# A fused conv-block and token-routing kernel: where VectorE searches for the places of the maxima

## The chip, the cores and the metric

The kernel runs on one core of a Trainium2 chip. The metric is the device time of one execution in microseconds; three executions of the kernel before took 1468.45 to 1473.43 us, with a median of 1470.79 us. The engines are called PE (TensorE matmul; PEld is its weight load), DVE (VectorE), ACT (ScalarE), POOL (GpSimd) and SP (SyncE, which issues the DMAs here).

## What is computed

A metaformer layer over x of shape (4, 128, 128, 128), read as tokens of 128 channels. The conv block runs first, then a mixture of experts in which each of 64 experts picks its 8 best tokens of a sequence.

```python
t = _ln(t); y1 = _ln(t)
t = t + (sigmoid(y1) * y1) @ W_out.T            # the attention's sum
y2 = _ln(t); wht = y2 @ W_whiten.T
k = square(relu(wht @ W_key.T)); kv = k @ W_value.T
t = t + sigmoid(wht @ W_recep.T) * kv
...
logits = _ln_t(t) @ gate_w.T + gate_b           # 64 experts
vals, idx = top_k(softmax over tokens, 8)       # per expert
out = experts(gathered tokens), added back at idx
```

## The kernel before

The tokens are cut into 64 units of 1024 tokens (a tile is 128 x 8 x 128, tokens on the partitions). One software pipeline runs over the units: in step i every engine works on several units at once, on unit i for the key and value products, on i+1 (called e) for the third layernorm and its transposition, on i+2 (f) for the attention's sum, on i+3 (a) and i+4 (d) for the first layernorms, on i-1 (b) for the end of the block, and on i-2 (c) for the logits and their maxima. Each engine executes its own list in the order written in its `step`, and waits on semaphores; nothing reorders the work at run time. The steps i = 5 to 32 and 33 to 56 run in loops of four unrolled steps; the others are written out. The experts follow behind the last step.

Names used below, with their lines:

- DVE, in the order of a step: z2 (L623, third layernorm's scaling of t1, of unit e), x1 (L648), the statistics stats3 (L617), y2_lo (L658), stats0 and stats1 (L617), z3 (L623), silu (L632), a transposition (L680), the maximum of 512 logits by eights (L684) and its negation (L686), rk (L692), t1 = t0 + attention (L699, two halves, the last half first), stats2 of t1 (L617), max_index (L703: MATCH_VALUE_LOAD and FIND_INDEX8), z0 (L709, eight instructions, first layernorm of unit d).
- POOL, in the order of a step: t0 (L380, then L383, from z0), the small layernorm arithmetic ln3 and ln1 (L355, L357, L359 for the reciprocal square root "rstd", L362), the residual t1 + x (L394), ln0, ln2 (L355, L359), and the two copies of the eight maxima and their places (L407, L408).
- ACT: relu and square of the four key chunks (L470, L475), y2_hi (L502), y1 (L511), tanh (L517), the logits (L523), the gate (L530), the exponential (L539), z1 (L479).
- PE: key and value products (L893, L908), transpositions (L883), the logits (L948), the attention (L967).

What waits for what around max_index: t1 waits for the residual of the unit before it, since that reads t1's old contents, and for the attention's matmuls, half by half. ln2 on POOL waits for stats2, z2 waits for ln2's rstd, t0 waits for z0. x1 and t1 read the PSUM tile `misc`, which PE, ACT and DVE use in turn; PE's transposition of z2 into it waits for x1. The places that max_index writes are read by POOL's copy L408; ACT's next logits (L523) wait until max_index has read the old ones.

Of the kernel before, what the change touches and what calls it, by code (L numbers as in the profile page):

```python
# [60 lines left out]
def metaformer_kernel(nc, x, cst, wff, outs):  # L61
    ctx = ExitStack()
    with ctx:
        def sb(name, shape, dt=F32):
            return ctx.enter_context(nc.sbuf_tensor(name, shape, dt))

        def sem(name):
            return ctx.enter_context(nc.semaphore(name))
# [43 lines left out]
        lg = sb("logits", [P, HALF])  # L112
# [8 lines left out]
        mx = sb("unit_max8", [P, 2, TOPK])  # L121
        mi = sb("unit_index8", [P, 2, TOPK], U32)
# [57 lines left out]
        def added(q, k):  # L180
# [30 lines left out]
        max_ready, index_ready, neg_ready, exp_ready, cand_kept = (  # L211
            sem("max_ready"), sem("index_ready"), sem("neg_ready"), sem("exp_ready"), sem("cand_kept"))
# [10 lines left out]
        def at(u, d):  # L223
            return (u[0] + d, u[1])
# [4 lines left out]
        def real(u):  # L229
            return u[1] is not None or 0 <= u[0] < UNITS  # L230

        def wait(eng, s, u, per=1, k=None):

            v = per * u[0] + (per if k is None else k)
            if u[1] is not None:
                eng.wait_ge(s, u[1] * (UNROLL * per) + v)
            elif v > 0:
                eng.wait_ge(s, v)

        def wait_dma(eng, s, u, n, each=1):  # L240

            v = 16 * each * (u[0] // n + 1)
            if u[1] is not None:
                eng.wait_ge(s, u[1] * (16 * each * UNROLL // n) + v)
            elif v > 0:
                eng.wait_ge(s, v)
# [358 lines left out]
        def _(dve):  # L605
            ts, tt, stt = nc.vector.tensor_scalar, nc.vector.tensor_tensor, nc.vector.scalar_tensor_tensor

            def half(t, h):
                return t[:, h * (GROUPS // 2):(h + 1) * (GROUPS // 2), :]

            def stats(n, src, source_ready=None, halves=(0, 1)):

                for k, h in enumerate(halves):
                    if source_ready:
                        source_ready(k + 1)
                    for g in range(h * GROUPS // 2, (h + 1) * GROUPS // 2, 2):
                        last = nc.vector.bn_stats(st[n][:, g:g + 2, :].rearrange("p a s -> p (a s)"), pair(src, g))  # L617
                last.then_inc(stats_ready[n], 1)

            def scale_rows(n, dst, src, u):  # L620

                wait(dve, ln_steps[n], u, LN_STEPS[n])
                tt(dst, src, rstd[n][:, :, None].to_broadcast([P, GROUPS, P]),  # L623
                   ALU.mult).then_inc(z_ready[n], 1)

            def flat(t):
                return t.rearrange("p g c -> p (g c)")

            def silu(f):

                wait(dve, tanh_ready, f)
                stt(out=sl, in0=sl, scalar=1.0, in1=y1, op0=ALU.add, op1=ALU.mult).then_inc(silu_ready, 1)  # L632

            def step(i):
                d, a, f, e, b, c = at(i, 4), at(i, 3), at(i, 2), at(i, 1), at(i, -1), at(i, -2)
                if real(f) and not real(e):

                    silu(f)
                if real(e):

                    wait(dve, z2_turned, at(e, -1))
                    scale_rows(2, z2, t1[:, :, :], e)
                if real(b):

                    wait(dve, rk_turned, b)
                    wait_dma(dve, x1_stored[b[0] % 2], at(b, -2), 2)
                    for h in range(2):
                        tt(flat(half(x1[:, b[0] % 2, :, :], h)), flat(half(res[:, b[0] % 2, :, :], h)),  # L648
                           ms[:, h * HALF:(h + 1) * HALF], ALU.add).then_inc(x1_ready, 1)
                if real(b):  # L650
                    stats(3, x1[:, b[0] % 2, :, :], lambda k: wait(dve, x1_ready, b, 2, k))
                if real(e):

                    wait(dve, recep_done, at(e, -2), 2)
                    for h in range(2):
                        wait(dve, y2_ready, e, 2, h + 1)
                        w = slice(h * HALF, (h + 1) * HALF)
                        tt(y2_lo[:, e[0] % 2, w], ms[:, w], y2_hi[:, e[0] % 2, w].bitcast(F32),  # L658
                           ALU.subtract).then_inc(y2_lo_ready, 1)
                if real(d):  # L660
                    wait(dve, z_ready[0], at(d, -1))
                    wait_dma(dve, x_loaded[d[0] % 4], d, 4)
                    stats(0, xt[:, d[0] % 4, :, :])
                if real(a):
                    wait(dve, t0_steps, a, 2)
                    stats(1, t0[:, a[0] % 2, :, :])
                if real(b):
                    scale_rows(3, z3, x1[:, b[0] % 2, :, :], b)
                if real(f) and real(e):
                    silu(f)  # L670
                if real(c):


                    wait(dve, cand_kept, at(c, -2), 2)
                    wait(dve, exp_ready, at(c, -2))
                    wait(dve, lg_ready, c)
                if real(b):
                    wait(dve, z_ready[3], b)
                    wait_dma(dve, tn_loaded[(b[0] - 1) % 2], at(b, -1), 2)
                    nc.vector.transpose(z3_cut[:, :].rearrange("p (j g r) -> p g j r", j=BLOCKS, r=32),  # L680
                                        z3.rearrange("p g (j r) -> p g j r", r=32)).then_inc(z3_blocked, 1)
                if real(c):

                    nc.vector.max(mx[:, c[0] % 2, :], lg[:, :]).then_inc(max_ready, 1)  # L684
                    wait(dve, max_ready, c)
                    ts(neg[:, c[0] % 2:c[0] % 2 + 1], mx[:, c[0] % 2, 0:1], -1.0, None, ALU.mult).then_inc(neg_ready, 1)  # L686
                if real(i):

                    wait(dve, value_done, i, CHUNKS)
                    wait(dve, recep_ready, i, 2)  # L690
                    wait(dve, rk_turned, at(i, -1))
                    stt(out=rk, in0=gate_r, scalar=1.0, in1=kv[:, :], op0=ALU.add,  # L692
                        op1=ALU.mult).then_inc(rk_ready, 1)
                if real(f):

                    wait(dve, res_ready, at(f, -1))
                    for n, h in enumerate((1, 0)):
                        wait(dve, att_done, f, 2, n + 1)
                        tt(flat(half(t1[:, :, :], h)), flat(half(t0[:, f[0] % 2, :, :], h)),  # L699
                           ms[:, h * HALF:(h + 1) * HALF], ALU.add).then_inc(t1_ready, 1)  # L700
                    stats(2, t1, lambda k: wait(dve, t1_ready, f, 2, k), (1, 0))
                if real(c):
                    nc.vector.max_index(mi[:, c[0] % 2, :], mx[:, c[0] % 2, :], lg[:, :]).then_inc(index_ready, 1)  # L703
                if real(d):

                    wait(dve, ln_steps[0], d, LN_STEPS[0])
                    wait(dve, t0_steps, a, 2)
                    for g in range(GROUPS):
                        last = ts(z0[:, g, :], xt[:, d[0] % 4, g, :], st[0][:, g, 1:2],  # L709
                                  rstd[0][:, g:g + 1], ALU.subtract, ALU.mult)  # L710
                    last.then_inc(z_ready[0], 1)
# [67 lines left out]
            def pool_picked(q):  # L779
# [7 lines left out]
                for k in range(TOPK):  # L787
# [8 lines left out]
                    if k % 2:  # L796
                        then(last)
                tt(pooled[:, q, 0, :], pooled[:, q, 0, :], pooled[:, q, 1, :], ALU.add).then_inc(pooling, 1)

            run_steps(dve, step, {1 - AHEAD: split_weights, UNITS - 3: lambda: find(0), UNITS - 2: lambda: locate(0),  # L800
                                  UNITS - 1: lambda: softmax(0), UNITS: lambda: picked_stats(0)})
            find(1)
# [302 lines left out]
```

## Time and profile before

| what | us |
|---|---|
| median of three runs | 1470.79 |
| the profiled execution | 1469.61 |
| its span, first to last instruction | 1467.8 |
| DVE busy in the span | 1262.3 |
| POOL busy | 1178.7 |
| ACT busy | 1144.8 |
| PE busy (modelled) | 1354.2 |

The granted clock of TensorE was 0.976 of full speed over the span. Busy time says how much work an engine has, not what sets the time: all four engines are busy for 78% to 92% of the span and wait for each other in every step. A timeline row gives the start and the duration of an instruction in us from the span's start; the bracket at its end is the idle time of its engine just before it and what is taken to have ended it.

### The profile page before, as it was taken

How to read it: one execution, taken by the hardware profiler on the slowest of the kernel's cores; microseconds unless marked ns; L12 is line 12 of the kernel's file. 1: busy time of each engine (PE TensorE's matmuls, PEld its weight loads, DVE VectorE, ACT ScalarE, POOL GpSimd, SP SyncE). 2: the span in 40 equal slices, each digit the busy share in tenths (PEclk: the TensorE clock that was granted, in tenths of full speed). 3: DMA queues.
4: the chain of work that ended last, by engine and by line, in shares of the span. 5: the costliest groups of instructions: out<-in, count | busy, mean ns of one | idle time of the engine just before them, and what ended most of it. 6: DMA issues, size and time to landing. Idle time of an engine off the chain costs nothing.

```text
span 1467.8 us, 23218 instructions
## 1 busy us (share of the span) xinstructions
PE 1354.2 (92%) x6552; PEld 885.6 (60%) x6552; DVE 1262.3 (86%) x2688; ACT 1144.8 (78%) x1651; POOL 1178.7 (80%) x1012
## 2 busy tenths in 40 slices
PE   3889999999999999999999999999999999991692
PEld 2656666666666666666666666666666666650362
DVE  4699999999999999999999999999999999876551
ACT  3679888889888888888888988888988888861220
POOL 6788889988888998888998888998888899633204
PEclk9999999999999999999999999999999999995797
DMA  2163323233333233332323332323333223227670
GB/s 86 34 239 116 115 94 106 89 113 114 114 100 100 92 108 114 114 110 90 101 100 115 114 114 96 100 89 114 114 114 100 100 93 118 77 91 256 258 329 29
DMA packets 70332, 171.49 MB, mean 117 GB/s; under 512 B 8208, under 2 KB 40976, under 8 KB 66064
## 3 DMA queue, kind: packets, MB, share of 16 engines
q1 hardware_dynamic: 69264, 168.85, 33.5%
q0 software_dynamic: 1024, 2.10, 0.5%
q8 instruction: 21, 0.34, 0.1%
q14 instruction: 23, 0.19, 0.0%
HBM read 102.76 MB, written 68.16 MB: 116 GB/s over the span
## 4 chain that ended last, share of the span: by engine, by line
PE 75%; DVE 16%; POOL 3%; issue 3%; DMA 1%; ACT 1%; SPq 0%; DVEq 0%; POOLq 0%
PE kv L908 24%; PE key L893 18%; PE misc L883 11%; PE misc L967 8%; PE misc L893 6%; PE misc L948 5%; DVE work L709 4%; DVE work L623 3%; DVE stats L617 3%; DVE t_tok L699 2%; DVE unit_index L703 1%; DVE x_tok L648 1%; PE key L1031 1%; PE misc L1031 1%; PE kv L1007 1%
## 5 line engine op out<-in xcount | busy, mean ns | idle before, releaser
L908 PE MATMUL kv<-hidden,constants 128*128 128x512 f32 x1024 | 498.0, 599 | 2.1 <-ACT hidden L475 2.1
L359 POOL TENSOR_TENSOR rstd<-var,minus_half 128x8 f32<-128x8 f32 x256 | 425.5, 1662 | 15.0
L470 ACT ACTIVATE hidden<-key,bias_key_recep 128x1024 f32<-128x1024 f32 x256 | 282.9, 1105 | 66.9 <-PE key L893 65.0
L908 PEld LDWEIGHTS kv<-hidden,constants 128*128 128x128 f32 x1024 | 180.3, 189 | 166.3 <-issue 113.5
L475 ACT ACTIVATE hidden<-hidden 128x1024 f32<-128x1024 f32 x256 | 271.2, 1059 | 8.1
L380 POOL TENSOR_TENSOR work<-work,g_b_twice 128x1024 f32<-128x1024 f32 x64 | 202.3, 3162 | 33.4 <-DVE work L709 33.3
L893 PE MATMUL key<-y_chan_hi,w_key_recep_hi 128*128 128x512 f32 x512 | 218.5, 427 | 0.0
L479 ACT ACTIVATE z_tok<-t_tok,shift,rstd 128x128 f32<-128x128 f32 x512 | 208.9, 479 | 7.5 <-POOL shift L362 7.5
L893 PE MATMUL key<-y_chan_lo,w_key_recep_hi 128*128 128x512 f32 x512 | 201.5, 394 | 0.0
L893 PE MATMUL key<-y_chan_hi,w_key_recep_lo 128*128 128x512 f32 x512 | 200.3, 391 | 0.0
L355 POOL TENSOR_TENSOR var<-stats,eps_of_sums 128x8 f32<-128x8 f32 x256 | 110.0, 430 | 111.0 <-DVE stats L617 106.6
L617 DVE BATCH_NORM_STATS2 stats<-x_tok 128x6 f32<-128x256 f32 x512 | 183.4, 420 | 2.0 <-DMA x_tok<-x_dram 2.0
L617 DVE BATCH_NORM_STATS2 stats<-t_tok 128x6 f32<-128x256 f32 x512 | 181.2, 417 | 4.2 <-POOL t_tok L383 4.2
L883 PEld LDWEIGHTS misc<-ident,work 128*128 128x128 f32 x1024 | 114.4, 141 | 112.4 <-DVE work L623 56.4
L883 PE MATMUL misc<-ident,work 128*128 128x128 f32 x1024 | 142.6, 279 | 20.5 <-DVE work L623 7.9
L383 POOL TENSOR_TENSOR t_tok<-work,g_b_twice 128x1024 f32<-128x1024 f32 x64 | 155.1, 2423 | 5.0
L394 POOL TENSOR_TENSOR residual_tok<-t_tok,x_tok 128x1024 f32<-128x1024 f32 x64 | 151.9, 2374 | 0.0
L699 DVE TENSOR_TENSOR t_tok<-t_tok,misc 128x512 f32<-128x512 f32 x128 | 82.6, 684 | 71.6 <-PE misc L967 41.1
L709 DVE TENSOR_SCALAR work<-x_tok,stats,rstd 128x128 f32<-128x128 f32 x512 | 137.2, 344 | 7.3 <-POOL rstd L359 7.3
L530 ACT ACTIVATE work<-misc,bias_key_recep 128x512 f32<-128x512 f32 x128 | 87.6, 689 | 66.3 <-PE misc L893 66.1
L967 PEld LDWEIGHTS misc<-constants,work 128*128 128x128 f32 x1024 | 127.2, 196 | 10.8 <-DVE work L632 5.9
L967 PE MATMUL misc<-constants,work 128*128 128x128 f32 x1024 | 128.1, 279 | 4.8 <-DVE work L632 4.8
(168 smaller groups left out, 2131.7 us busy)
## 6 DMA issues: line engine op xcount, KB each, us to landing
x_tok<-x_dram SPq DMA_DIRECT2D x64, 512.0 KB, 4.0
out_dram<-x_tok SPq DMA_DIRECT2D x64, 512.0 KB, 2.7
z_parked_rows<-z_blocks SPq DMA_DIRECT2D x256, 128.0 KB, 3.5
work<-z_parked_rows SPq DMA_DIRECT2D x64, 512.0 KB, 3.2
expert_weights<-wff_dram SPq DMA_DIRECT2D x16, 1024.0 KB, 9.4
work<-wff_dram SPq DMA_DIRECT2D x8, 1024.0 KB, 13.0
hidden<-wff_dram SPq DMA_DIRECT2D x4, 1024.0 KB, 8.7
x_tok<-wff_dram SPq DMA_DIRECT2D x4, 1024.0 KB, 11.2
```

Source lines behind the costliest of these rows:

```text
L359: tt(out=rs, in0=var, in1=g_half[:, :], op=ALU.pow).then_inc(s, 1)
L380: nc.gpsimd.tensor_tensor(out=z0, in0=z0, in1=gb0[:, 0:1, :].to_broadcast([P, GROUPS, P]), op=ALU.mult).then_inc(t0_steps, 1)
L383: nc.gpsimd.tensor_tensor(out=t0[:, a[0] % 2, :, :], in0=z0, in1=gb0[:, 1:2, :].to_broadcast([P, GROUPS, P]), op=ALU.add).then_inc(t0_step ...
L470: nc.scalar.activation(hid[:, ch, :], kps[ch % 2][:, :], ACT.Relu, bias=bias_kr[:, ch:ch + 1]).then_inc(relu_done, 1)
L475: nc.scalar.activation(hid[:, ch, :], hid[:, ch, :], ACT.Square).then_inc(sq_done, 1)
L479: last = nc.scalar.activation(z1[:, g, :], t0[:, u[0] % 2, g, :], ACT.Identity, bias=shift1[:, g:g + 1], scale=rstd[1][:, g:g + 1])
L617: last = nc.vector.bn_stats(st[n][:, g:g + 2, :].rearrange("p a s -> p (a s)"), pair(src, g))
L709: last = ts(z0[:, g, :], xt[:, d[0] % 4, g, :], st[0][:, g, 1:2], rstd[0][:, g:g + 1], ALU.subtract, ALU.mult)
L883: last = turn(ms[:, g * P:(g + 1) * P], src(g), ident[:, :])
L893: last = mm(dst[:, h * HALF:(h + 1) * HALF], wt[:, w:w + P], y[:, i[0] % 2, h * HALF:(h + 1) * HALF], start=(n == 0), stop=(n == 2))
L908: last = mm(kv[:, h * HALF:(h + 1) * HALF], col("w_value")[:, ch * P:(ch + 1) * P], hid[:, ch, h * HALF:(h + 1) * HALF], start=(ch == 0), ...
L967: last = mm(ms[:, g * P:(g + 1) * P], sl[:, g * P:(g + 1) * P], col("w_out"), start=True, stop=True)
```

## The change

max_index is issued directly behind rk and ahead of the attention's sum t1, instead of behind stats2. It carries its semaphore along. No instruction is added or removed, and no wait is added: it stands behind the same DVE instructions that produced its inputs.

```diff
                     stt(out=rk, in0=gate_r, scalar=1.0, in1=kv[:, :], op0=ALU.add,
                         op1=ALU.mult).then_inc(rk_ready, 1)
+                if real(c):
+                    nc.vector.max_index(mi[:, c[0] % 2, :], mx[:, c[0] % 2, :], lg[:, :]).then_inc(index_ready, 1)
                 if real(f):
 
                     wait(dve, res_ready, at(f, -1))
...
                     stats(2, t1, lambda k: wait(dve, t1_ready, f, 2, k), (1, 0))
-                if real(c):
-                    nc.vector.max_index(mi[:, c[0] % 2, :], mx[:, c[0] % 2, :], lg[:, :]).then_inc(index_ready, 1)
                 if real(d):
```

## Rows read from the trace of the kernel before

**Rows 1.** Page, the chain that ended last: shares of the span by engine
```profile
PE 75%; DVE 16%; POOL 3%; issue 3%; DMA 1%; ACT 1%; SPq 0%; DVEq 0%; POOLq 0%
```

**Rows 2.** Waits of DVE: total us, times, longest us
```profile
DVE t_tok L699 <- PE misc L967: 41.1, 38, 1.2
DVE t_tok L699 <- POOL residual_tok L394: 30.3, 27, 2.4
```

**Rows 3.** Groups of DVE by form: count, busy us, mean ns, idle before
```profile
L703 DVE FIND_INDEX8 unit_index<-unit_max,logits 128x8 uint32<-128x512 f32 x64 | 44.0, 687 | 0.0
```

**Rows 4.** Timeline of DVE in one step (start us, us)
```profile
710.74 1.28 DVE L699 TENSOR_TENSOR t_tok<-t_tok,misc 128x512 f32<-128x512 f32 x2 [1.14 <-PE misc L967]
...
713.28 0.07 DVE L703 MATCH_VALUE_LOAD unit_index<-unit_max,logits 128x8 f32 x1
...
713.94 2.14 DVE L709 TENSOR_SCALAR work<-x_tok,stats,rstd 128x128 f32<-128x128 f32 x8
716.01 1.21 DVE L623 TENSOR_TENSOR work<-t_tok,rstd 128x1024 f32<-128x1024 f32 x1
```

**Rows 5.** Timeline of POOL in the same step
```profile
708.24 2.38 POOL L394 TENSOR_TENSOR residual_tok<-t_tok,x_tok 128x1024 f32<-128x1024 f32 x1
...
713.72 1.71 POOL L359 TENSOR_TENSOR rstd<-var,minus_half 128x8 f32<-128x8 f32 x1
...
715.44 0.26 POOL L408 CAST cand_index<-unit_index 128x8 uint32 x1
...
716.26 3.19 POOL L380 TENSOR_TENSOR work<-work,g_b_twice 128x1024 f32<-128x1024 f32 x1 [0.57 <-DVE work L709]
```

**Rows 6.** Timeline of PE in the same step: the attention's sixteen matmuls
```profile
708.76 1.95 PE L967 MATMUL misc<-constants,work 128*128 128x128 f32 x16
```

**Rows 7.** Timeline: t1 of the first and the last affected step
```profile
113.29 1.28 DVE L699 TENSOR_TENSOR t_tok<-t_tok,misc 128x512 f32<-128x512 f32 x2 [0.96 <-POOL residual_tok L394]
...
1267.88 1.29 DVE L699 TENSOR_TENSOR t_tok<-t_tok,misc 128x512 f32<-128x512 f32 x2 [0.80 <-POOL residual_tok L394]
```

**Rows 8.** Timeline of ACT and DVE later in the step of rows 4
```profile
718.07 1.06 ACT L475 ACTIVATE hidden<-hidden 128x1024 f32<-128x1024 f32 x1
...
719.32 1.09 ACT L502 ACTIVATE y_chan_hi<-misc 128x512 fp32r<-128x512 f32 x2 [0.19 <-PE misc L883]
...
719.95 1.29 DVE L658 TENSOR_TENSOR y_chan_lo<-misc,y_chan_hi 128x512 fp32r<-128x512 f32 x2 [0.16 <-ACT y_chan_hi L502]
...
720.55 1.11 ACT L470 ACTIVATE hidden<-key,bias_key_recep 128x1024 f32<-128x1024 f32 x1
...
723.96 1.06 ACT L517 ACTIVATE work<-work 128x1024 f32<-128x1024 f32 x1
...
725.05 1.23 DVE L632 SCALAR_TENSOR_TENSOR work<-work 128x1024 f32<-128x1024 f32 x1
```

**Rows 9.** Timeline of a start-up step, which has no max_index and no copies yet
```profile
91.81 1.29 DVE L699 TENSOR_TENSOR t_tok<-t_tok,misc 128x512 f32<-128x512 f32 x2 [1.89 <-POOL residual_tok L394]
...
94.83 1.70 POOL L359 TENSOR_TENSOR rstd<-var,minus_half 128x8 f32<-128x8 f32 x1
...
96.57 2.36 POOL L380 TENSOR_TENSOR work<-work,g_b_twice 128x1024 f32<-128x1024 f32 x1
96.64 3.37 DVE L623 TENSOR_TENSOR work<-t_tok,rstd 128x1024 f32<-128x1024 f32 x1
```

**Rows 10.** Timeline of a late step, which has copies but no z0 and no t0
```profile
1270.87 1.65 POOL L359 TENSOR_TENSOR rstd<-var,minus_half 128x8 f32<-128x8 f32 x1
1272.47 0.19 POOL L407 COPY cand_values<-unit_max 128x8 f32<-128x8 f32 x1
1272.60 0.19 POOL L408 CAST cand_index<-unit_index 128x8 f32<-128x8 uint32 x1
1272.62 1.25 DVE L623 TENSOR_TENSOR work<-t_tok,rstd 128x1024 f32<-128x1024 f32 x1 [1.45 <-POOL rstd L359]
```

**Rows 11.** Timeline: z3 of DVE arriving between two short instructions of POOL
```profile
1261.30 0.20 POOL L355 TENSOR_TENSOR var<-stats,eps_of_sums 128x8 f32<-128x8 f32 x1
...
1261.36 1.22 DVE L623 TENSOR_TENSOR work<-x_tok,rstd 128x1024 f32<-128x1024 f32 x1 [0.46 <-POOL rstd L359]
...
1261.46 1.19 POOL L357 TENSOR_TENSOR neg_mean<-zeros,stats 128x8 f32<-128x8 f32 x1
```

## The prediction, made before the changed kernel was run

> **What bounds the kernel now.** I read the chain of waits on the page first, then the waits of DVE, then the timeline of one step on each engine. The chain gives PE three quarters of the span [rows 1], and a reader who stops there would say that a DVE instruction can't matter. But the chain is built from the waits that the profile infers, and one of these repeats in every step: DVE idles ahead of t1, 38 times put down to PE's attention matmuls and 27 times to POOL's residual, with the same length of about 1.1 us [rows 2, 4]. Two releasers that change places with equal waits are nearly tied, and the timeline says which counts. t1 starts at 710.74; POOL's residual ended at 708.24 + 2.38 = 710.62 [rows 4, 5]. The sixteen attention matmuls run from 708.76 to 710.71, so the first half, all that t1's first instruction needs, was done near 709.75 [rows 6]. So t1 follows POOL's residual, by 0.12 us, and PE had 0.9 us to spare there.
>
> From this a ring follows that never rests: residual (POOL), t1, stats2, max_index, z0 and z2 (DVE), then x1, the transposition of z2 (PE), y2_hi and the last relu and square (ACT), tanh, silu (DVE), and again POOL's ln1 and residual. max_index sits in it, and it sits right behind a place where DVE idles 1.14 us. The ring's period is 19.91 us: t1 starts at 113.29 and 58 steps later at 1267.88 [rows 7], (1267.88 - 113.29) / 58.
>
> **The change part by part.** Removed behind stats2: from the start of MATCH_VALUE_LOAD at 713.28 to the start of z0 at 713.94 are 0.66 us per step [rows 4]; FIND_INDEX8 itself takes 0.687 us and idles nowhere [rows 3]. Added behind rk: the same 0.66 us, inside the idle 1.14 us that ends with the residual. 0.48 us of cover remain, so I cost the addition at nothing; without that cover it would cost up to 0.66 per step and the change would be neutral. No DMA and no wait moves along. max_index passes two waits of t1, and nobody waits longer for it: its readers, POOL's copies, come after ln2's rstd as before, and ACT's next logits come a whole stage later.
>
> z0 then starts 0.66 earlier and ends at 715.42 instead of 716.08. Who uses that? z2 is next on DVE, but it needs ln2's rstd, which hangs on stats2 and doesn't move: it ends at 713.72 + 1.71 = 715.43 [rows 5]. The lag from that end to z2 is seen where z2 waits for nothing else: 94.83 + 1.70 = 96.53 to 96.64, and 1270.87 + 1.65 = 1272.52 to 1272.62, so 0.10 [rows 9, 10]. z2 starts at 715.53 or 715.54 instead of 716.01: 0.47 earlier, not 0.66. That is the most that the ring can gain per step, and POOL's idle 0.57 ahead of t0 [rows 5] goes for the same reason.
>
> What is late next? x1 and PE's transposition follow z2 directly, so all that hangs on them moves 0.47 too. But y2_hi, which ACT copies out of that transposition, stands behind the square of chunk 2, which ends at 718.07 + 1.06 = 719.13, and y2_hi starts at 719.32: only 0.19 is free there [rows 8]. The square belongs to a second ring, of ACT and PE alone, from the last relu (720.55) through y1, the logits, the gate and key products, back to that square. Both rings touch: y2_hi frees y2_lo, y2_lo leads on DVE to silu, silu leads through POOL to t1. I count the round trip through both, in one step's times relative to t1 = 0 (710.74): last relu at 9.81 - 0.47 = 9.34; from it to the end of the next square of chunk 2, 719.13 + 19.91 - 720.55 = 18.49; y2_hi to y2_lo 719.95 - 719.32 = 0.63; y2_lo to silu 725.05 - 719.95 = 5.10; silu to the next t1, 710.74 + 19.91 - 725.05 = 5.60 [rows 4, 7, 8]. The sum, 39.16, spans two steps: 19.58 each, a gain of 0.33. Two small things in it are slack: neighbours on one engine overlap (z0 ends at 716.08, z2 starts at 716.01 [rows 4]; I allow the same 0.07 for y2_hi behind its square), and silu starts 0.03 behind tanh's end at 725.02 [rows 8], so it waited for tanh and not for DVE. I take 0.07 for both together, half of which counts per step: a gain of 0.37. The bounds are 0.47 (the ACT ring has more slack than I count) and 0.19 (nothing ahead of y2_hi on ACT moves).
>
> The sum: z0 exists for 58 steps that have a max_index (steps 2 to 59), 58 x 0.37 = 21.5 us. In the start-up there is no max_index and in the last steps no z0, and there I take nothing. Against the profiled execution, 1469.61 - 21.5 = 1448.1; the median of the runs is 1.2 above that execution, so 1449.3. The bounds give 58 x 0.47 = 27.3, to 1443.5, and 58 x 0.19 = 11.0, to 1459.8.
>
> **Rivals.** *z2 loses the race against t0: slower.* In the start-up steps, the only ones without max_index, t0's first instruction starts at 96.57 and z2 0.07 behind it at 96.64, and z2 then takes 3.37 us instead of 1.21: it stood still until t0 was done [rows 9, 4]. In the steady step z2 starts first, at 716.01, and t0 at 716.26 takes 3.19 instead of 2.36 [rows 4, 5, 9]. So whichever starts first keeps the other out, and the change takes away exactly the delay of z0 and z2 that separated them. The start-up step took 113.29 - 91.81 = 21.48 us [rows 7, 9], 1.57 more than the steady one. If t0 came first in all 58 steps, the time would be 1470.8 + 58 x 1.57 = 1562; in one unrolled step of four, 15 x 1.57 - 43 x 0.37 = +8, 1479. It decides at t0 starting before z2, that is before 715.54. Against it: the start-up steps have no copies between rstd and t0. With them POOL is busy until 715.44 + 0.26 = 715.70, at best 715.63 if the cast takes 0.19 as in the late step [rows 5, 10], and z0's end at 715.42 plus the 0.18 from 716.08 to 716.26 gives 715.60. t0 thus comes 0.06 to 0.16 behind z2. A z2 that starts while the cast is running loses 0.04 (1.25 instead of 1.21 [rows 10, 4]), and when a DVE product came 0.06 behind one short POOL instruction and 0.10 ahead of the next, DVE ran at once and POOL's next waited, 1.19 us [rows 11]. The margin is thin; I give it 0.11.
>
> This race is a rule of the Trainium skill too: "SBUF — State Buffer", section "SBUF: two separate sides", says that DVE and GpSimd share a port pair as an exclusive lock, taken for the whole instruction by whoever starts first, where DVE reads two SBUF inputs. The trace agrees on both sides (3.37 for z2 behind t0, 3.19 for t0 behind z2 [rows 9, 5]). "Perfetto Trace Analysis", section "GPSIMD Instruction", warns that a GpSimd span's ends are unreliable; by that my 0.06 to 0.16 could be off by as much, which is why this rival isn't smaller.
>
> *max_index is held beside the residual: no change.* It now runs beside POOL's residual, and no row shows FIND_INDEX8 beside a large POOL instruction. If it had to stand until 710.62, it would end at 711.28 and t1 would come 0.54 later; with z2's 0.47 that is +0.07 per step, +4 us, 1475. The same place in the table belongs to any ring I have not seen that eats the gain. Against it: FIND_INDEX8 reads one tensor, not two as the instructions of the race do. 0.09.
>
> That the change does not do what it says is no case of its own: DVE runs its list in the order written.
>
> **How the numbers follow.** Forecast faster 0.80 (1449.3), slower by the race 0.11 (1479 to 1562), no change 0.09 (1475 or less). 0.3%, about 4.4 us, is what a measurement of this kernel can tell from no change; so faster 0.80, same 0.09, slower 0.11. The range must hold the whole first case: 1443.5 to 1459.8, widened by the 2.5 us that runs of one kernel lie from their median: 1441 to 1462.
>
> **What would show it.** In the changed profile: max_index directly behind rk, an idle of about 0.5 us between it and t1, t1 still about 0.12 behind the residual's end; z0 starting where stats2 ends; z2 0.10 behind rstd's end and about 1.2 us long; t0 behind z2 and with no idle ahead of it; y2_hi without idle behind its square; t1 to t1 in 19.5 to 19.6 us. A z2 of 3.4 us shows the race lost; a t1 later than 0.2 behind the residual shows max_index held; a period under 19.45 shows that the limit on ACT was not there.

## The result, and the profile after

The changed kernel took 1452.66 us (median of four executions, 1451.66 to 1455.78), the kernel before 1469.65 us beside it: a ratio of 0.9884, with a 95% interval of 0.9858 to 0.9909. It is faster by 17.0 us; 21.5 us were forecast, to 1449.3 in a range of 1441 to 1462.

The profiled execution of the changed kernel is its slowest, 1455.78 us. 1.5 us of that lie in the start-up, ahead of the first changed step, where t1 starts at 114.79 instead of 113.29 [rows 7], and 1.1 us behind the last t1 (1454.0 - 1271.98 against 1467.8 - 1286.89). The stretch that the change touches is free of it: 58 steps between the same two t1 as before.

Timeline of DVE in the changed kernel, t1 of the first and of the last of the 58 steps, and the search in one of them (start us, us):

```profile
114.79 1.29 DVE L701 TENSOR_TENSOR t_tok<-t_tok,misc 128x512 f32<-128x512 f32 x2 [0.28 <-POOL residual_tok L394]
...
722.03 0.68 DVE L695 FIND_INDEX8 unit_index<-unit_max,logits 128x8 uint32<-128x512 f32 x1
723.36 1.28 DVE L701 TENSOR_TENSOR t_tok<-t_tok,misc 128x512 f32<-128x512 f32 x2 [0.65 <-POOL residual_tok L394]
...
1252.69 1.28 DVE L701 TENSOR_TENSOR t_tok<-t_tok,misc 128x512 f32<-128x512 f32 x2
```

(1252.69 - 114.79) / 58 = 19.62 us per step against 19.91 [rows 7]: 0.29 less, 58 times, 16.7 us. That is nearly all of the 17.0 us by which the medians differ. DVE's idle ahead of t1, 1.14 us before [rows 4], is 0.65 in this step.

Timeline of POOL around the same t1: the residual that frees it, and rstd, the second copy and t0 in the step ahead of it:

```profile
706.62 1.71 POOL L359 TENSOR_TENSOR rstd<-var,minus_half 128x8 f32<-128x8 f32 x1
...
708.34 0.19 POOL L408 CAST cand_index<-unit_index 128x8 uint32 x1
708.48 3.37 POOL L380 TENSOR_TENSOR work<-work,g_b_twice 128x1024 f32<-128x1024 f32 x1
...
720.86 2.38 POOL L394 TENSOR_TENSOR residual_tok<-t_tok,x_tok 128x1024 f32<-128x1024 f32 x1
```

The residual ends at 723.24 and t1 starts at 723.36, the same 0.12 as before. The search ran beside the residual and took 0.68 us, as alone [rows 3]. t0 follows the copy without idle; the 0.57 us that it waited for z0 [rows 5] are gone.

Timeline of DVE and ACT in the step ahead of that t1, which answer rows 4 and 8:

```profile
704.82 1.42 DVE L617 BATCH_NORM_STATS2 stats<-t_tok 128x6 f32<-128x256 f32 x4
706.15 2.14 DVE L709 TENSOR_SCALAR work<-x_tok,stats,rstd 128x128 f32<-128x128 f32 x8
708.36 1.24 DVE L623 TENSOR_TENSOR work<-t_tok,rstd 128x1024 f32<-128x1024 f32 x1
...
711.00 1.06 ACT L475 ACTIVATE hidden<-hidden 128x1024 f32<-128x1024 f32 x1
711.97 1.07 ACT L502 ACTIVATE y_chan_hi<-misc 128x512 fp32r<-128x512 f32 x2
...
712.58 1.29 DVE L658 TENSOR_TENSOR y_chan_lo<-misc,y_chan_hi 128x512 fp32r<-128x512 f32 x2 [0.41 <-ACT y_chan_hi L502]
```

z0 now starts where stats2 ends (704.82 + 1.42 = 706.24, with an overlap of 0.09), and z2 starts at 708.36, 0.03 behind rstd's end at 708.33: the wait for rstd has taken the place of the search. y2_hi starts without idle behind its square (711.97, the square ends at 712.06), where it had 0.19 us of idle before [rows 8], and y2_lo on DVE now waits 0.41 us for it. So the second ring, ACT's, has come to bind, and not in this step alone: in all 58 steps y2_hi starts 0.09 to 0.10 us ahead of its square's end, directly behind it, as it did in about one step in four before.

The waits of DVE in the changed kernel (total us, times, longest us) say the same:

```profile
DVE t_tok L701 <- POOL residual_tok L394: 27.7, 41, 2.4
DVE y_chan_lo L658 <- ACT y_chan_hi L502: 22.7, 50, 2.7
DVE t_tok L701 <- PE misc L967: 9.4, 21, 0.6
```

The two rows of t1 were 71.4 us together [rows 2] and are 37.1: the 34 us less are near the 58 x 0.66 = 38 us of search that DVE now has there instead of behind stats2.

One thing was not forecast. The steps are no longer alike: t1 to t1 takes 19.5 and 19.75 us in turn. Timeline of ACT, POOL and DVE in two successive steps: tanh, z3, silu, ln1's first instruction (L355) and ln1's rstd (L359):

```profile
716.43 1.06 ACT L517 ACTIVATE work<-work 128x1024 f32<-128x1024 f32 x1
716.46 1.21 DVE L623 TENSOR_TENSOR work<-x_tok,rstd 128x1024 f32<-128x1024 f32 x1
716.70 2.16 POOL L355 TENSOR_TENSOR var<-stats,eps_of_sums 128x8 f32<-128x8 f32 x1 [0.50 <-DVE stats L617]
717.58 1.22 DVE L632 SCALAR_TENSOR_TENSOR work<-work 128x1024 f32<-128x1024 f32 x1
718.99 1.63 POOL L359 TENSOR_TENSOR rstd<-var,minus_half 128x8 f32<-128x8 f32 x1
...
736.11 1.20 DVE L623 TENSOR_TENSOR work<-x_tok,rstd 128x1024 f32<-128x1024 f32 x1
736.15 1.06 ACT L517 ACTIVATE work<-work 128x1024 f32<-128x1024 f32 x1
736.26 1.11 POOL L355 TENSOR_TENSOR var<-stats,eps_of_sums 128x8 f32<-128x8 f32 x1 [0.26 <-DVE stats L617]
737.24 1.23 DVE L632 SCALAR_TENSOR_TENSOR work<-work 128x1024 f32<-128x1024 f32 x1
738.49 1.63 POOL L359 TENSOR_TENSOR rstd<-var,minus_half 128x8 f32<-128x8 f32 x1
```

In the second step ln1's first instruction ends with z3 and rstd starts 0.02 us behind silu's end (737.24 + 1.23 = 738.47). In the first it stands behind z3 and silu both, 2.16 us, and rstd starts 0.19 behind silu's end (718.80), because the instruction between the two (L357) has still to run. silu starts 1.12 and 1.13 us behind z3's start, so nearly alike; what differs is tanh, which silu needs. It had ended 0.09 us before silu started in the first step (716.43 + 1.06 = 717.49) and 0.03 in the second (737.21). There are 29 such long instructions in the changed kernel, one for every second step, and in each of these steps tanh had ended 0.083 us or more before silu (up to 0.253). In all the others it had ended 0.032 to 0.076 before. There are none in the kernel before, where tanh ended 0.031 to 0.055 before silu in every step.

### The profile page after: what moved, and what is told of

The parts are those of the page before. It is cut to its first block, busy times and chain, and to the rows that moved or that the text cites. A ratio compares the mean times of both kernels' runs of the same rounds, so it can differ in the third digit from the quotient of the medians.

```text
span 1454.0 us, 23218 instructions
## 1 busy us (share of the span) xinstructions
PE 1345.1 (93%) x6552; PEld 887.3 (61%) x6552; DVE 1262.9 (87%) x2688; ACT 1140.3 (78%) x1651; POOL 1179.8 (81%) x1012
## 4 chain that ended last, share of the span: by engine, by line
PE 88%; DVE 4%; POOL 4%; issue 1%; DMA 1%; ACT 1%; SPq 0%; DVEq 0%; POOLq 0%
PE kv L908 30%; PE key L893 23%; PE misc L883 12%; PE misc L967 8%; PE misc L893 6%; PE misc L948 5%; PE kv L1007 1%; POOL rstd L359 1%; PE key L1031 1%; PE misc L1031 1%; DVE stats L617 1%; DVE work L623 1%; POOL out_dram L458 1%; PE key L1021 1%; DMA work<-z_parked_rows 1%
## 5 line engine op out<-in xcount | busy, mean ns | idle before, releaser
L359 POOL TENSOR_TENSOR rstd<-var,minus_half 128x8 f32<-128x8 f32 x256 | 425.6, 1662 | 15.0
L355 POOL TENSOR_TENSOR var<-stats,eps_of_sums 128x8 f32<-128x8 f32 x256 | 140.4, 549 | 123.0 <-DVE stats L617 121.5
L380 POOL TENSOR_TENSOR work<-work,g_b_twice 128x1024 f32<-128x1024 f32 x64 | 212.5, 3321 | 4.9 <-DVE work L709 4.8
L883 PE MATMUL misc<-ident,work 128*128 128x128 f32 x1024 | 137.9, 277 | 15.1 <-DVE work L623 8.7
```

The source lines that it names most:

```text
L359: tt(out=rs, in0=var, in1=g_half[:, :], op=ALU.pow).then_inc(s, 1)
L380: nc.gpsimd.tensor_tensor(out=z0, in0=z0, in1=gb0[:, 0:1, :].to_broadcast([P, GROUPS, P]), op=ALU.mult).then_inc(t0_steps, 1)
L883: last = turn(ms[:, g * P:(g + 1) * P], src(g), ident[:, :])
```

## The experiments

My theory: the search stood on a ring of POOL, DVE, PE and ACT that sets the period; its new place is covered by DVE's idle ahead of t1; the gain per step is cut first by rstd (0.47) and then by the round trip through ACT's ring. The rivals: PE sets the period, as the chain of waits has it; the race of z2 and t0 doesn't exist or has another cause; the lost part of the gain went somewhere else.

**Is the search on the ring before, and off it after?** Both kernels with the search issued twice, the first time into a tile of its own (mi2); here the kernel before:

```diff
                 if real(c):
+                    nc.vector.max_index(mi2[:, c[0] % 2, :], mx[:, c[0] % 2, :], lg[:, :])
                     nc.vector.max_index(mi[:, c[0] % 2, :], mx[:, c[0] % 2, :], lg[:, :]).then_inc(index_ready, 1)
```

> The kernel before with the search issued twice in its old place (the first time into a tile that nobody reads). If the search stands on the ring that sets the period (residual, t1, stats2, search, z0, z2, ...), each of 58 steps gets 0.66 us longer: +38 us, about 1508. If PE sets the period, as the chain of waits has it, DVE's extra work is hidden and the time stays at 1470.

Measured: 1508.49 us, a ratio of 1.027 (1.0252 to 1.0287) to the kernel before. Timeline of DVE:

```profile
710.86 1.29 DVE L700 TENSOR_TENSOR t_tok<-t_tok,misc 128x512 f32<-128x512 f32 x2 [1.11 <-PE misc L969]
...
713.45 0.69 DVE L704 FIND_INDEX8 second_index<-unit_max,logits 128x8 uint32<-128x512 f32 x1
...
714.11 0.69 DVE L705 FIND_INDEX8 unit_index<-unit_max,logits 128x8 uint32<-128x512 f32 x1
...
714.71 2.13 DVE L711 TENSOR_SCALAR work<-x_tok,stats,rstd 128x128 f32<-128x128 f32 x8
```

z0 starts 0.65 us later behind t1 (714.71 - 710.86 against 713.94 - 710.74) and the step takes 20.55 us instead of 19.91. The idle of 1.11 ahead of t1 stays whole: DVE is the slower by all of its added work and still idles in every step. PE as the bound is ruled out.

> The changed kernel with the search issued twice in its new place. DVE's idle ahead of t1 is there 0.45 us in one step and 0.65 to 0.71 us in the next. If it is cover, the second search of 0.66 us is hidden in every second step and makes t1 0.21 us late in the others: 0.1 us per step, +6 us, about 1459. If the move did not take the search off the path but only shifted it, +38 us, about 1491.

Measured: 1454.98 us, ratio 0.9903 (0.9886 to 0.992). Timeline of DVE:

```profile
741.41 0.69 DVE L696 FIND_INDEX8 second_index<-unit_max,logits 128x8 uint32<-128x512 f32 x1
...
742.07 0.69 DVE L697 FIND_INDEX8 unit_index<-unit_max,logits 128x8 uint32<-128x512 f32 x1
742.80 1.28 DVE L703 TENSOR_TENSOR t_tok<-t_tok,misc 128x512 f32<-128x512 f32 x2
```

2.3 us more than the changed kernel, which the intervals don't tell from nothing; t1 to t1 is 19.63 us against 19.62. I expected 6 us. So the new place covers even a second search almost wholly. t1 does come late, 0.20 to 0.26 us behind the residual instead of 0.12 in more than half of the steps. But silu to t1, 5.78 and 5.62 us in turn in the changed kernel, becomes 5.77 and 5.74, and a pair of steps takes 39.27 us instead of 39.25: the pair seems to hang on the longer of the two lags alone.

**Is ACT's ring the limit that is left?** The exponential, 0.7 us per step, goes from behind the relu and square of chunk 0 to ahead of them, in the changed kernel and in the one before:

```diff
+                if real(c):
+                    wait(act, neg_ready, c)
+                    nc.scalar.activation(ex[:, :], lg[:, :], ACT.Exp, bias=neg[:, c[0] % 2:c[0] % 2 + 1],
+                                         accum_out=csum[:, bass.ds(num(c), 1)]).then_inc(exp_ready, 1)
                 if real(e):
                     relu(e, 0)
                     square(e, 0)
-                if real(c):
-                    wait(act, neg_ready, c)
-                    nc.scalar.activation(ex[:, :], lg[:, :], ACT.Exp, bias=neg[:, c[0] % 2:c[0] % 2 + 1],
-                                         accum_out=csum[:, bass.ds(num(c), 1)]).then_inc(exp_ready, 1)
```

> The changed kernel with ACT's exponential (0.7 us per step) taken from behind the square of chunk 0 to ahead of the relu of chunk 0, where ACT idles 0.7 us. The square of chunk 2 then ends some 0.6 us earlier and no longer holds y2_hi. If the round trip through ACT's ring is what limits the changed kernel at 19.62 us per step, the limit that is left is z2 behind rstd, 19.45: 58 x 0.17 = 10 us faster than the changed kernel, about 1443. If POOL's lock on its small layernorm instructions or PE is the limit, nothing changes: 1453.

> The kernel before with the same move of ACT's exponential, without the move of the search. y2_hi waits there for PE and not for the square, so if ACT's ring binds only after the change, the time stays within 3 us of 1470. If ACT's order is worth something by itself, it gains the same 10 us here: 1460.

Measured: with the search moved 1444.78 us, ratio 0.9837 (0.9816 to 0.9858); without, 1469.24 us, ratio 1.0006 (0.9996 to 1.0015). The same edit is worth 8 us behind the change and nothing ahead of it. Timeline of ACT and DVE with both:

```profile
706.52 1.06 ACT L475 ACTIVATE hidden<-hidden 128x1024 f32<-128x1024 f32 x1
707.92 1.09 ACT L502 ACTIVATE y_chan_hi<-misc 128x512 fp32r<-128x512 f32 x2 [0.34 <-PE misc L883]
708.56 1.29 DVE L658 TENSOR_TENSOR y_chan_lo<-misc,y_chan_hi 128x512 fp32r<-128x512 f32 x2 [0.36 <-ACT y_chan_hi L502]
```

y2_hi waits for PE again, 0.34 us, and no longer for its square (707.58). t1 to t1 is 19.49 us; the limit by rstd alone was put at 19.45. The round trip through ACT is shown as the second limit. How much of the 0.13 us per step is y2_hi's and how much the long ln1 instruction's is not separated by this run, since silu waits for tanh in every step here and none of the 29 long ones is left. What holds the last 0.04 is open.

**Is the race of z2 and t0 real, and how near was it?** Four kernels, all from the changed one. In the first, POOL's copies go ahead of ln2, so that nothing stands between rstd and t0, as in the start-up [rows 9]. In the last step the experts' first gather, gather(0), thereby comes behind the copies too:

```diff
-                if real(f):
-                    ln(2, f)
-                if i == (UNITS - 1, None):
-
-                    gather(0)
...
                     nc.gpsimd.tensor_copy(cidx[:, bass.ds(v, TOPK)], mi[:, c[0] % 2, :]).then_inc(cand_kept, 1)
+                if real(f):
+                    ln(2, f)
+                if i == (UNITS - 1, None):
+
+                    gather(0)
```

In the second DVE also issues an instruction of 128x1 between z0 and z2:

```diff
                     last.then_inc(z_ready[0], 1)
+                    ts(tick[:, :], g_half[:, 0:1], 1.0, None, ALU.mult)
```

In the third that instruction reads ident instead, 128x128. The fourth has the instruction of the third, and its copies stay in their place.

> The changed kernel with POOL's two copies of the maxima moved from between ln2's rstd and t0 to ahead of ln2, where POOL idles 0.9 us. Nothing then stands on POOL between rstd and t0, as in the start-up steps. t0 waits for z0, which ends 0.04 us before rstd; in the looped steps z0's end to t0's start took 0.18 us in the kernel before and 0.08 in the written-out steps, so t0 would start 0.14 (0.04) us behind rstd's end, and z2 starts 0.03 to 0.10 behind it. By the race, z2 stays first in most looped steps and loses in the half dozen written-out ones, 1.57 us each: about +9 us, 1462, and up to 1545 if the looped ones are lost too. If no such race exists, POOL is only rid of 0.4 us: 1453 or a little less. In each step z2 should take 3.4 us where t0 starts first and 1.2 us where z2 starts first.

Measured: 1469.87 us, ratio 1.0006 (0.9994 to 1.0018): the whole gain was gone. Timeline of DVE and POOL in a looped and in a written-out step:

```profile
710.34 1.23 DVE L623 TENSOR_TENSOR work<-t_tok,rstd 128x1024 f32<-128x1024 f32 x1
710.44 3.37 POOL L380 TENSOR_TENSOR work<-work,g_b_twice 128x1024 f32<-128x1024 f32 x1
...
1181.12 2.35 POOL L380 TENSOR_TENSOR work<-work,g_b_twice 128x1024 f32<-128x1024 f32 x1
1181.19 3.38 DVE L623 TENSOR_TENSOR work<-t_tok,rstd 128x1024 f32<-128x1024 f32 x1
```

The looped steps take 19.48 and 19.75 us as before the edit. Their z2 is first by 0.10 us in every fourth step and by 0.01 to 0.02 in the others, and that is enough. Six written-out steps with t0 first take 21.1 to 21.5 us. Each costs some 1.86 us over the changed kernel's 19.62, not the 1.57 that I set, which is the price over the kernel before: 11 us. Another 3.5 us lie behind the last t1 (1466.9 - 1281.42 against 1454.0 - 1271.98). They are not the race's. Timeline of POOL, the first gather of the experts, in the changed kernel:

```profile
1300.43 2.15 POOL L440 DMA_INDIRECT x_tok<-out_dram,rows  x1 [0.19 <-issue]
```

and in this one:

```profile
1319.79 1.21 POOL L440 DMA_INDIRECT x_tok<-out_dram,rows  x1 [0.65 <-issue]
```

It starts 38.4 us behind the last t1 instead of 28.5, and that is the second thing that the edit moves. The two kernels below whose copies are moved as well also take 185 us behind their last t1, and the one whose copies stay takes 179.

> The same, and DVE issues one more instruction of 128x1 (some 0.15 us) between z0 and z2, into a tile that nobody reads. z2 can then start 0.1 us behind rstd's end at the earliest, or later. By the race t0 is first in all steps that have z0: z2 is held for t0's 2.4 us, 1.57 to 1.9 us more per step over the kernel before, 1560 to 1580. By cost alone it is 58 x 0.15 = 9 us at most: 1462.

Measured, in one execution: 1468.8 us; my expectation fell. Timeline of DVE and POOL:

```profile
710.27 0.14 DVE L713 TENSOR_SCALAR tick<-minus_half 128x1 f32<-128x1 f32 x1
710.43 1.23 DVE L624 TENSOR_TENSOR work<-t_tok,rstd 128x1024 f32<-128x1024 f32 x1
...
710.53 3.37 POOL L381 TENSOR_TENSOR work<-work,g_b_twice 128x1024 f32<-128x1024 f32 x1
```

The added instruction fits into DVE's wait for rstd, and z2 starts where it would have started. It decided nothing, so the two kernels with the longer one followed.

> As the run before it, but the instruction that DVE issues between z0 and z2 is one of 128x128 (0.27 us to the next), longer than DVE's wait for rstd there, so that z2 starts some 0.2 us behind rstd's end and t0 is first by about 0.1 us. By the race all 56 looped and written-out steps with a z0 are lost: z2 takes 3.4 us, t1 to t1 21.5 us, 1454 + 52 x 1.85 = 1560 or somewhat less. By cost alone it is 58 x 0.2 = 12 us over the run before it: 1481.

> The changed kernel, copies where they are, with the same 128x128 instruction between z0 and z2. It measures the margin of the race: t0 starts 0.05 to 0.13 us behind z2 in the changed kernel, and z2 is pushed back by about 0.15 to 0.2. By the race most or all steps are lost: 1540 to 1570. If the margin is larger than that, z2 keeps its place and the time is 1453 + 58 x 0.17 = 1463 at most.

Measured, in one execution each: 1578.08 and 1570.59 us, 18 us above and at the top of what I set. Timeline of DVE and POOL in the first:

```profile
706.37 0.22 DVE L713 TENSOR_SCALAR tick<-ident 128x128 f32<-128x128 f32 x1
706.62 2.36 POOL L381 TENSOR_TENSOR work<-work,g_b_twice 128x1024 f32<-128x1024 f32 x1
706.74 3.32 DVE L624 TENSOR_TENSOR work<-t_tok,rstd 128x1024 f32<-128x1024 f32 x1
```

and in the second:

```profile
702.42 2.35 POOL L381 TENSOR_TENSOR work<-work,g_b_twice 128x1024 f32<-128x1024 f32 x1
702.43 3.42 DVE L624 TENSOR_TENSOR work<-t_tok,rstd 128x1024 f32<-128x1024 f32 x1
```

An instruction of 0.22 us costs 118 us, because z2 comes 0.01 us too late. In the second kernel z2 is first in 13 of the 58 steps, by 0.06 us, and these take 19.9 to 20.3 us; in the other 45 it comes 0.003 to 0.010 us behind t0, and they take 21.6 us and more, mostly 21.7 or 22.8. In the first kernel all 58 are lost. So the race is real, its loser waits for the winner's whole instruction, and the changed kernel wins it by little: where the copies stay in their place, 0.05 to 0.13 us.

**Does the race also cost the start-up?** The kernel with search and exponential moved gets two small copies on POOL in those start-up steps that have none:

```diff
+                if real(f) and not real(c):
+                    for n in range(2):
+                        nc.gpsimd.tensor_copy(hold[:, n, :], g_half[:, :])
                 if real(c):
                     wait(pool, index_ready, c)
```

> The changed kernel with ACT's exponential moved as in the earlier run, and two small copies on POOL (128x8, into a tile that nobody reads) between ln2 and t0 in the start-up steps that have no copies of their own. By the race the three start-up steps whose z2 takes 3.4 us now have z2 first, and some 1.6 us each are gained: 1444.8 - 5 = 1440. If these steps are long for another reason (filling of the pipeline), nothing changes: 1445.

Measured: 1439.09 us (1438.94 to 1439.39), ratio 0.9789 (0.9772 to 0.9805). Timeline of DVE and POOL in a start-up step:

```profile
73.24 0.32 POOL L406 COPY hold<-minus_half 128x8 f32<-128x8 f32 x2
73.46 1.23 DVE L627 TENSOR_TENSOR work<-t_tok,rstd 128x1024 f32<-128x1024 f32 x1
73.52 3.41 POOL L381 TENSOR_TENSOR work<-work,g_b_twice 128x1024 f32<-128x1024 f32 x1
```

z2 is first there and takes 1.23 instead of 3.37 us [rows 9]. By the medians, copies of no use make the kernel 5.7 us faster. By the traces, the two later of the three start-up steps go from 21.74 and 21.48 us to 19.97 and 19.37, 3.9 us together. The first of them goes from 21.11 to 17.90, but without any edit that touches it, it takes anything from 18.85 to 21.11 in the kernels above, so not all of that is the race's. This kernel beats both of the case, by 31 and 14 us.

**Where did the missing 0.08 us per step go?** Suspected: ln1's first instruction stands behind z3 and silu because silu follows z3 without a break. The changed kernel with one small instruction between them:

```diff
                 if real(f) and real(e):
+                    if real(b):
+                        ts(tick[:, :], g_half[:, 0:1], 1.0, None, ALU.mult)
                     silu(f)
```

> The changed kernel with one small DVE instruction (128x1, 0.1 to 0.15 us to the next) between z3 and silu, two-input instructions that POOL's small layernorm instructions can't run beside. In the changed kernel ln1's first instruction stands behind both of them in every second step (2.2 us instead of 1.1), and rstd then starts 0.18 us behind silu's end instead of 0.02. If that is because silu follows z3 without a break, the break lets it through: no ln1 instruction of 2.2 us is left, and of the 0.13 us more that DVE spends per step only about 0.05 is seen: +3 us, 1456. If the long ln1 instruction has another cause, they stay, and silu's delay counts in full: 58 x 0.13 = +7.5 us, 1460.

Measured: 1451.66 us, ratio 0.988 (0.9864 to 0.9897). The line of ln1's and the other layernorms' first instruction (count; ns least/median/most, first and last start), in the changed kernel:

```profile
L355 POOL TENSOR_TENSOR var<-stats,eps_of_sums x256: 192/210/2247, 5.6 to 1312.8; 128x8 f32<-128x8 f32 x128
```

and with the break:

```profile
L356 POOL TENSOR_TENSOR var<-stats,eps_of_sums x256: 191/210/1188, 5.5 to 1308.3; 128x8 f32<-128x8 f32 x128
```

The longest goes from 2247 to 1188 ns; none of the 29 long ones is left, although tanh ends up to 0.32 us before silu. The added instruction delays silu by 0.06 us and t1 to t1 is 19.58 us, not more: more work on the bound engine, and no slower, where I had set 3 us more. The cause is shown by the trace; its price, 0.04 us per step or 2 us, is below what the runs tell apart.

## Why the prediction was right

- *What bounds the kernel.* The ring through POOL's residual, against the page's 75% for PE: right, by the doubled search (+39 us where 38 were expected).
- *The addition at nothing.* Right: t1 still starts 0.12 behind the residual, and the idle ahead of it in the step shown is 0.65 us, and 0.44 in the step before it, where 0.48 were forecast.
- *The removal, 0.66 cut to 0.47 by rstd.* Right: z2 starts 0.03 to 0.10 behind rstd, 4.74 to 4.82 us behind t1 instead of 5.27, which is 0.45 to 0.53 earlier.
- *The round trip through ACT's ring.* Right in kind, and the term that was mis-sized. I put the two steps at 39.16 less 0.07, they took 2 x 19.62 = 39.24: 0.15 more. Two more rows of the changed kernel, t1 and the last relu, let the sum be done again, up to the t1 at 723.36:

```profile
684.14 1.29 DVE L701 TENSOR_TENSOR t_tok<-t_tok,misc 128x512 f32<-128x512 f32 x2 [0.70 <-POOL residual_tok L394]
...
693.50 1.12 ACT L470 ACTIVATE hidden<-key,bias_key_recep 128x1024 f32<-128x1024 f32 x1 [0.25 <-PE key L893]
```

| term | forecast | these rows | mean of such pairs |
|---|---|---|---|
| t1 to the last relu | 9.34 | 9.36 | 9.37 |
| relu to the square's end | 18.49 | 18.56 | 18.55 |
| overlap of y2_hi, and tanh | -0.07 | -0.09 | -0.10 |
| y2_hi to y2_lo | 0.63 | 0.61 | 0.65 |
| y2_lo to silu | 5.10 | 5.00 | 4.99 |
| silu to t1 | 5.60 | 5.78 | 5.78 |
| sum | 39.09 | 39.22 | 39.25 |

The pairs are those whose relu waits for PE, every second one. The largest miss is silu to t1, which I had read as fixed: ln1's rstd starts 0.19 behind silu's end instead of 0.02. I had also counted silu's wait for tanh as slack to be gained. It was gained, 0.1 us of it, but with that wait went the break in which ln1's instruction had slipped through. The 18.49 was a little small too, as it was read in the one step of the loop's four that leaves most room ahead of y2_hi. So 0.29 us per step came instead of 0.37, 17 us instead of 21.5.
- *Start-up and last steps at nothing.* Nearly: behind the last of the 58 steps t1 to t1 grew from 19.01 us (1286.89 - 1267.88) to 19.29, since the search there fills an idle of 0.32 us and needs 0.66.
- *The race.* Won in every step that has the copies, by 0.05 to 0.13 us; 0.06 to 0.16 were forecast. The margin was thin: an instruction that pushed z2 back by 0.13 us lost it in 45 of 58 steps. "SBUF — State Buffer", section "SBUF: two separate sides", of the Trainium skill says that of a GpSimd instruction and a VectorE one with two SBUF inputs whichever starts first gets the shared port pair for the whole instruction, and the other blocks. The traces agree, down to a lead of 0.01 us. "Perfetto Trace Analysis", section "GPSIMD Instruction", of the Trainium skill says to treat a GPSIMD instruction's span in a profile as unreliable. Whether the ends shown here are true no run shows; the lag from rstd's shown end to z2 was 0.03 or 0.10 us in each of the 58 steps, so such ends served for comparison.
- *The search held beside the residual.* It was not: 0.68 us beside it, 0.687 alone.

## What to carry to other kernels

An instruction belongs into its engine's idle time on the path that sets the period, and the profile's chain may name another engine for that path: look for two releasers that change places with the same wait, and double the suspect to see. Before a step is made shorter, work out which wait ends last next and by how much; here that gave the gain to within a quarter, and it named the next edit, ACT's exponential, which was worth nothing before and 8 us after. Where VectorE and GpSimd both run long two-input instructions, list who starts first and by how much, since a tenth of a microsecond of lead can be worth 100 us.

## What the runs showed of the hardware

- The lead that decides between DVE's and POOL's two-input instructions is as small as the trace resolves: 0.01 us ahead z2 took 1.23 us, 0.01 us behind 3.42.
- A short POOL instruction held by one DVE instruction of this kind can be held by the next as well. In the changed kernel that happened in all steps in which the second had what it waited for 0.083 us or more before its start, and in none in which this came 0.076 us or less before. With a 128x1 instruction between the two, which moved the second by 0.06 us, it never happened.
- In the looped steps some lags are longer by 0.09 us than in the written-out ones: the residual's end to t1 took 0.12 in the loops (710.62 to 710.74 [rows 4, 5]) and 0.03 to 0.04 outside (113.26 to 113.29 [rows 7]), in the kernel before, whose POOL has there:

```profile
110.88 2.38 POOL L394 TENSOR_TENSOR residual_tok<-t_tok,x_tok 128x1024 f32<-128x1024 f32 x1
```
